# Pair products of a recommendation tower on 64x64 tiles of TensorE's array, with seven packing copies

## The diff under test

In `t_units` a matmul becomes four on quarters of the array: the two pairs of rows of a group (`side`) lie on partitions 0-63 and 64-127, and the field half `c` goes to result partitions 0-63 or 64-127. The 109 result rows become two blocks, 64 and 45, written beside each other in the columns. A unit is four groups of one side, and each step fills two banks; four banks rotate. To this end the host orders the rows of the ids anew. The moments of both field halves therefore already lie on both halves of the partitions: `pack` is seven copies within `tsum`, with no separate `packs`, and `cin` has 6 and 34 terms, all on 128 partitions, where it had 5 and 31. The banks freed hold the first layer's result of one tile, and that layer runs for one tile with 128 columns, not for two with 256. Waits, marks and the order of the tail follow.

```diff
-UNIT = 2
-UNITS = GROUPS // UNIT
+SIDES = 2
+UNIT = 4
+UNITS = GROUPS // UNIT * SIDES
...
-        T_BANKS = 3
+        T_BANKS = 4
...
             def pack(t, n):
-                into = packs
...
-                for c in range(2):
-                    first, second = 32 * 2 * c, 32 * (2 * c + 1)
...
-                    nc.vector.tensor_copy(into[first:first + UPPER, P28:P28 + N28, :],
-                                          tsum[upper, n, other_at:other_at + N28, :])
...
-                for j, (lo, hi) in enumerate(CROSS):
-                    last = nc.vector.tensor_copy(into[32 * j:32 * j + HF, P1:P1 + hi - lo, :],
-                                                 tsum[FIELD0:ROWS, n, HF + lo:HF + hi, :])
-                for dst, src, count in ((HF, TS, HF), (SMALL, TS + HF + SMALL, HF - SMALL), (ONE, TS + ONE, 1)):
-                    last = nc.vector.tensor_copy(tsum[LOW:2 * LOW, n, dst:dst + count, :],
-                                                 tsum[0:LOW, n, src:src + count, :])
+                def move(quadrant, slot, source, field, count, rows=UPPER):
+                    return nc.vector.tensor_copy(tsum[32 * quadrant:32 * quadrant + rows, n, slot:slot + count, :],
+                                tsum[32 * source:32 * source + rows, n, U + field:U + field + count, :])
+                move(FAR[0], U_Z2, 0, HF + FREE, N_Z2)
+                move(NEAR[0], U_Z2, 0, HF, FREE)
+                move(NEAR[1], U_Z2, 2, 0, FREE)
+                move(NEAR[1], U_Z2 + FREE, 2, HF + TALL, HF - TALL)
+                for lo, hi, quadrant, slot in CROSS[1:]:
+                    last = move(quadrant, U_Z1 + slot if slot < N_Z1 else U + ONE, 1, HF + lo, hi - lo, HF)
...
             def unit_out(t, n, u):
-                columns = UNIT * Q
-                src = psum[0:ROWS, u % T_BANKS, 0:columns * 2 * TS].rearrange("p (b s) -> p s b", b=columns)
+                columns = UNIT * SIDES
+                src = psum[:, u % T_BANKS, 0:columns * 2 * TS].rearrange("p (b s) -> p s b", b=columns)
...
             def t_units(t, n, half):
+                phases = UNITS // SIDES
+                for v in range(half * phases // 2, (half + 1) * phases // 2):
...
                     for j in range(UNIT):
-                        g = UNIT * u + j
-                        at = j * Q * 2 * TS
-                        dst = psum[0:ROWS, u % T_BANKS, at:at + Q * 2 * TS]
-                        dst = dst.rearrange("p (q s) -> p q s", q=Q)
-                        for c in range(2):
-                            last = nc.tensor.matmul(dst[:, :, c * TS:(c + 1) * TS], pairs[:, half, g % HALF, c, :],
-                                                    diag[:, g, :, :], start=True, stop=True)
+                        g = UNIT * v + j
+                        at = j * SIDES * 2 * TS
+                        for block, rows in enumerate((slice(0, LOW), slice(LOW, ROWS))):
+                            for side in range(SIDES):
+                                part, quarters = slice(LOW * side, LOW * side + LOW), slice(SIDES * side, SIDES * side + SIDES)
+                                for c in range(2):
+                                    dst = psum[LOW * c:LOW * c + rows.stop - rows.start, (SIDES * v + side) % T_BANKS,
+                                               at:at + SIDES * 2 * TS]
+                                    dst = dst.rearrange("p (q s) -> p q s", q=SIDES)[:, :, block * TS:(block + 1) * TS]
+                                    last = nc.tensor.matmul(dst, pairs[part, half, g % HALF, c, rows],
+                                                            diag[part, g, quarters, :], start=True, stop=True)
+                                if j == UNIT - 1 and block == 1:
+                                    last.then_inc(t_full, 1)
...
             def cin(t, n):
-                terms = [(V_ONE, moments, ONE, 2 * LOW)] + [(V_P1 + a, packed, P1 + a, KP) for a in range(N1S)]
+                terms = [(V_ONE, ONE)] + [(V_Z1 + a, U_Z1 + a) for a in range(N_Z1)] + [(V_Z1 + N_Z1, U + ONE)]
...
-                terms = [(V_OTHER + nu, moments, HF + nu, 2 * LOW) for nu in range(HF)]
-                terms += [(V_OWN + mu - SMALL, moments, mu, 2 * LOW) for mu in range(SMALL, HF)]
-                terms += [(V_P28 + a, packed, P28 + a, KP) for a in range(N28)]
+                terms = [(V_LOW + m, m) for m in range(F)] + [(V_Z2 + a, U_Z2 + a) for a in range(N_Z2)]
...
-            def layer1(i):
+            def layer1(t, n):
...
-                    nc.tensor.matmul(dst, top1d[:, cols], denseT[:, bass.ts(i, 2 * NP)], start=True, stop=False)
+                    nc.tensor.matmul(dst, top1d[:, cols], denseT[:, bass.ts(t, NP)], start=True, stop=False)
...
-                            last = nc.tensor.matmul(dst, top1[:, s, cols], z[:, s, :, :].rearrange("p n b -> p (n b)"),
+                            last = nc.tensor.matmul(dst, top1[:, s, cols], z[:, s, n, :],
```

More of the change, by code:

```diff
@@ L82 @@
 UPPER = CONST + 1 - LOW
-SMALL = 7
 TALL = 10
[L89 to L103, removed]
+U = TS
+FREE, U_Z2 = 5, U + 5
+N_Z2 = HF - FREE
+NEAR, FAR = (0, 3), (1, 2)
+U_Z1, N_Z1 = U + HF, 4
+CROSS = [(0, 4, 1, 0), (4, 8, 2, 0), (8, 12, 3, 0), (12, 13, 3, 4)]
+V_ONE, V_Z1 = 0, 1
+V_LOW = V_Z1 + N_Z1 + 1
+V_Z2 = V_LOW + F
+NV = V_Z2 + N_Z2
 PARTS = 3
@@ L111 @@
 PER_BANK = 5
-MARK_UNITS = (1, 4, 6, 8, 10, 12, 14, 15)
-MARK_TERMS = (6, 12, 18, 24, 30)
+MARK_PHASES = (0, 2, 3, 5, 6, 7)
+MARK_TERMS = (6, 13, 20, 26, 32, 38)
 EARLY, AHEAD = 12, 6
@@ L156, in build @@
         diag = sb("diag", [NP, GROUPS, Q, F + 1])
[L157 to L160, removed]
+        PAIRS_SIZE = 2 * HALF * 2 * ROWS
+        work = sb("work", [NP, PAIRS_SIZE])
+        pairs = work[:, :].rearrange("p (n g c x) -> p n g c x", n=2, g=HALF, c=2)
         t_area = sb("t_area", [NP, 2 * 2 * TS * NP])
@@ L210, in build, with z_ps, h1_ps @@
         dense_raw = part_of_tsum(1, TILES * ND).rearrange("p (t c) -> p t c", c=ND)
[L211 to L215, removed]
+        dense = part_of_tsum(0, TILES * 3 * K).rearrange("p (t c) -> p t c", c=3 * K)
+        top_raw = part_of_tsum(0, N1 + N2)[0:3 * K, :]
+        TOP_AT = MOVED
+        top1_raw, top2_raw = (work[:, TOP_AT + 8 * NP * n:TOP_AT + 8 * NP * (n + 1)].rearrange("p (a x) -> p a x", a=a)
                               for n, a in enumerate((2, N1 // NP)))
-        last_packs = work[:, 0:PACK_SIZE].rearrange("p (s b) -> p s b", s=NPACK)
-        assert PACK_SIZE <= PAIRS_SIZE // 2
+        assert TOP_AT + 16 * NP <= PAIRS_SIZE
         last_h1_hi, last_h1_lo = (part[:, :, :, :].rearrange("p a n b -> p (a n b)") for part in (z_hi, z_lo))
         psum = ctx.enter_context(nc.psum_tensor("psum", [NP, 8, BANK], fp32))
-        T_BANKS = 3
-        z_ps = psum[:, 3, :]
+        T_BANKS = 4
+        def z_ps(t):
+            return psum[:, 1 if isinstance(t, int) and t == TILES - 1 else 5, :]
         def h2_ps(t):
             return psum[:, 7 if isinstance(t, int) and t == TILES - 1 else 6, 0:N2]
-        h1_ps = psum[:, 4:6, :].rearrange("p c (a n b) -> p (c a) n b", n=2, b=NP)
+        def h1_ps(t):
+            return psum[:, 0 if isinstance(t, int) and t == TILES - 1 else 4, :].rearrange("p (a b) -> p a b", b=NP)
         def h1_parts(t):
@@ L266, in build @@
         pairs_ready = sem("pairs_ready")
-        pieces_out, packs_ready = sem("pieces_out"), sem("packs_ready")
-        last_packs_zero = sem("last_packs_zero")
+        banks_zero = sem("banks_zero")
+        packs_ready = sem("packs_ready")
         t_full, t_out = sem("t_full"), sem("t_out")
@@ L289, in build @@
                    [(c, 1, 0, LOW, LOW * c, V_ONE) for c in range(2)]
-                   + [(c, 1, LOW, CONST + 1 - c, 32 * ONE_UPPER[c][0], V_P1 + ONE_UPPER[c][1]) for c in range(2)])]
-        for j, (lo, hi) in enumerate(CROSS):
-            v_jobs.append(([("cross", 0, nu, HF) for nu in range(lo, hi)], [(0, hi - lo, 0, HF, 32 * j, V_P1)]))
+                   + [(c, 1, LOW, CONST + 1 - c, LOW * c, V_Z1 + N_Z1) for c in range(2)])]
+        for lo, hi, quadrant, slot in CROSS:
+            v_jobs.append(([("cross", 0, nu, HF) for nu in range(lo, hi)], [(0, hi - lo, 0, HF, 32 * quadrant, V_Z1 + slot)]))
         JOBS_W1 = len(v_jobs)
@@ L296, in build @@
                 hi = min(lo + 4, HF)
-                at = (32 * 2 * c, V_P28 + lo) if lo < N28 else (32 * (2 * c + 1), V_P28 + NU_LAST)
-                v_jobs.append(([("other", c, nu, CONST + 1) for nu in range(lo, hi)],
-                               [(0, hi - lo, 0, LOW, LOW * c, V_OTHER + lo), (0, hi - lo, LOW, CONST + 1, *at)]))
+                moves = [(0, hi - lo, 0, LOW, LOW * c, V_LOW + HF * (1 - c) + lo)]
+                near, far = max(min(hi, FREE) - lo, 0), max(lo, FREE)
+                if near:
+                    moves.append((0, near, LOW, CONST + 1, 32 * NEAR[c], V_Z2 + lo))
+                if far < hi:
```

(175 more changed lines are left out.)

24 lines of the change are left out of this document (10 added, 14 removed).

## What the kernel has to compute

```python
e = jnp.stack([tbl_f[ids[:, f]] for f in range(26)], axis=1)      # [2048, 26, 32]
x1 = einsum('bik,bjk,hij->bhk', e, e, W1) + b1                    # W1 [128, 26, 26]
x2 = einsum('bik,bjk,hij->bhk', x1, e, W2) + b2                   # W2 [128, 128, 26]
z = sum(concatenate([x1, x2], axis=1), axis=-1)                   # [2048, 256]
h = concatenate([z, dense_ctx], axis=1)                           # dense_ctx [2048, 16]
h = maximum(h @ W_top1 + b_top1, 0)                               # [2048, 512]
h = maximum(h @ W_top2 + b_top2, 0)                               # [2048, 256]
y = h @ W_top3                                                    # [2048, 1]
```

## Where the time went without the edit

| | |
|---|---|
| time, median of 3 runs | 520.94 us (520.73 to 525.14) |
| profiled execution | 518.15 us, span 516.3 us |
| granted TensorE clock, mean | 0.993 |
| TensorE matmul busy | 485.2 us (94%), 5314 instructions |
| VectorE busy | 452.6 us (88%), 1253 instructions |
| GpSimd busy | 374.6 us (73%) |
| ScalarE busy | 259.9 us (50%), 528 instructions |
| chain that ended last | PE 62%, VectorE 18%, issue 8%, GpSimd 5%, DMA 5% |

### Its profile

How to read it: one execution, slowest core, us unless ns; L and a number is a source line. 1 busy time by engine, 2 the same in 40 slices (tenths; PEclk the granted TensorE clock), 3 DMA queues, 4 the chain that set the end, 5 groups by cost and what they waited for, 6 DMA issues and landing times.

```text
span 516.3 us, 13706 instructions
## 1 busy us (share of the span) xinstructions
PE 485.2 (94%) x5314; PEld 477.4 (92%) x5314; DVE 452.6 (88%) x1253; ACT 259.9 (50%) x528; POOL 374.6 (73%) x275
## 2 busy tenths in 40 slices
PE   3999889859799999999999999999999999999987
PEld 3888879859799999999999999999999999999987
DVE  6699989399898989997999899998999899989642
ACT  7967736355535554645454554545364636355401
POOL 5878878858788878887878788887888788850000
PEclk9999999979999999999999999999999999999999
DMA  6630112020201112020202020201111020000000
GB/s 206 171 100 11 22 47 60 12 62 10 52 21 31 41 20 52 10 58 12 58 11 57 10 61 9 56 10 31 40 23 43 12 58 10 9 11 2 1 0 3
DMA packets 14050, 19.58 MB, mean 38 GB/s; under 512 B 5171, under 2 KB 11576, under 8 KB 13886
## 3 DMA queue, kind: packets, MB, share of 16 engines
q0 software_dynamic: 8512, 4.38, 8.1%
q1 hardware_dynamic: 5502, 14.73, 7.9%
HBM read 19.08 MB, written 0.01 MB: 37 GB/s over the span
## 4 chain that ended last, share of the span: by engine, by line
PE 62%; DVE 18%; issue 8%; POOL 5%; DMA 5%; ACT 1%; SPq 0%; DVEq 0%; POOLq 0%; ACTq 0%
PE psum L885 25%; PE psum L907 12%; PE psum L926 10%; DVE work L651 7%; DVE onehot L477 6%; POOL emb L388 5%; PE psum L949 4%; DMA emb<-in_tbl,idx 3%; PE psum L971 3%; PE psum L901 2%; PE psum L838 2%; DMA t_area<-in_L_rec_W 2%; PE psum L859 2%; DVE embT L633 2%; DVE ids_left L472 1%
## 5 line engine op out<-in xcount | busy, mean ns | idle before, releaser
L388 POOL DMA_INDIRECT emb<-in_tbl,idx x266 | 371.9, 1398 | 87.2 <-issue 59.0
L885 PE MATMUL psum<-diag,work 128*109 128x108 f32 x2048 | 208.4, 261 | 10.1 <-DVE work L651 7.8
L885 PEld LDWEIGHTS psum<-diag,work 128*109 128x109 f32 x2048 | 202.5, 177 | 11.0 <-DVE work L651 8.5
L755 ACT COPY t_area<-psum 109x432 f32<-109x432 f32 x256 | 132.8, 520 | 122.6 <-PE psum L885 120.9
L651 DVE TENSOR_TENSOR work<-embT 128x32 f32<-128x32 f32 (+12 forms) x416 | 129.3, 384 | 0.0
L739 ACT COPY diag<-embT 32x416 f32<-32x416 f32 x128 | 69.9, 546 | 28.5 <-DVE embT L633 26.9
L907 PE MATMUL psum<-t_area,v 128*128 128x128 f32 x608 | 70.5, 275 | 0.0
L907 PEld LDWEIGHTS psum<-t_area,v 128*128 128x128 f32 x608 | 69.2, 192 | 0.0
L926 PE MATMUL psum<-table_parts,onehot 125*128 125x96 bf16 x1350 | 62.2, 206 | 5.8 <-DVE onehot L477 4.0
L926 PEld LDWEIGHTS psum<-table_parts,onehot 125*128 125x128 bf16 x1350 | 59.9, 98 | 7.2 <-DVE onehot L477 5.4
L477 DVE TENSOR_SCALAR onehot<-ids_left 125x1280 bf16<-125x1280 bf16 (+1 forms) x150 | 58.0, 457 | 0.5
(11 more groups left out here) (103 smaller groups left out, 455.4 us busy)
## 6 DMA issues: line engine op xcount, KB each, us to landing
ids_all<-in_short_ids SPq DMA_DIRECT2D x15, 625.0 KB
emb<-in_tbl,idx POOLq DMA_INDIRECT x266, 3.1
t_area<-in_L_rec_W SPq DMA_DIRECT2D x1, 1664.0 KB, 8.0
work<-in_W_top SPq DMA_DIRECT2D x2, 512.0 KB, 11.9
onehot<-in_tbl SPq DMA_DIRECT2D x5, 156.2 KB
onehot<-in_tbl SPq DMA_DIRECT2D x5, 125.0 KB
t_area<-in_L_rec_W SPq DMA_DIRECT2D x1, 338.0 KB, 3.6
idx<-in_ids SPq DMA_DIRECT2D x4, 52.0 KB, 1.9
```

What stands on the lines that cost most here:

```text
L388: eng.indirect_dma_start(emb[n][:, f * K:(f + 1) * K], None, tables[f], bass.IndirectOffsetOnAxis(ap=idx[:, t * F + f:t * F + f + 1], axis=0),
L755: nc.scalar.copy(dst, src).then_inc(t_out, 1)
L885: last = nc.tensor.matmul(dst[:, :, c * TS:(c + 1) * TS], pairs[:, half, g % HALF, c, :], diag[:, g, :, :], start=True, stop=True)
```

## Forecast, written ahead of the run

TensorE was taken to bound the kernel, VectorE close behind. Per tile, 3.9 us less in pair products, plus 0.9 for second-order sums and 0.6 for the first layer: net 2.4, times 16, 38 us, so 482 us, range 452 to 558.

## Timing with the edit

Slower: a run takes 5.5% more time than it did.

The changed kernel takes 553.31 us (median of 10 runs, 546.95 to 558.15); beside it the kernel before took 521.11 us. The ratio is 1.055, 95% interval 1.050 to 1.060: 5.5% slower. Some executions of a kernel fall in a second, slower state, so the ratios, and the microseconds that this document calls lost, gained or given back, go by the mean of the other executions, which is 550.0 us here and 521.5 us before: a loss of some 28 us. The time lies inside the range that was given, on the side that was not forecast.

The account below looks back on a forecast made before the run.

Parts of the forecast that it names:

- The pair products: TensorE's 128 matmuls a tile, split into 512 on array quarters: about 12.5 us falls to 8.6, paced by ScalarE's evictions.
- That rival: In TensorE's quartered fp32 matmuls only two overlap: 13.4 us a tile for 12.5, ending at 560 us; slower by over 1%: 0.32.
- The step: First dense layer on TensorE, run per tile with 128 columns: nothing to 1.5 us more a tile, 0.6 taken.
- the upper bound: First dense layer on TensorE: 1.5 us more a tile if each instruction keeps its spacing despite half the columns.
- The second-order sums: TensorE's sums grow from 36 to 40 terms: eight more instructions at 0.116 us, plus 0.9 us a tile.
- VectorE's relief: VectorE loses ten of seventeen packing copies, about 5 us a tile; this only lets TensorE's gain through.

## Looking back

### Why the prediction was wrong

**The main cause.** The forecast was 482 us, a gain of 38; the kernel took 553.31 (ratio 1.055), a loss of some 28. What was left out of the sum is the code. Quartering the pair products, with the terms added beside it, takes TensorE from 5,314 to 11,810 matmul instructions, and a pass of its two-tile loop from about 1,300 matmul and load instructions to 2,900. The old loop stayed loaded; the new one was fetched anew in each pass (from 220 to 430 us, inside the loop, 45 packets of instructions, none before; 99 and 22 in all), and TensorE stood still, up to 3.5 us at a time, at the branch back and inside the pair products. With a loop of one tile, every matmul, order and wait the same, one packet came in that stretch and 42 in all, and the changed kernel took 515.95 us, 1.1% less than the kernel before: some 35 us were late code and what followed from it. With the two-tile loop written out instead, so that no branch leads back, it took 531.14 us (median of four runs), and about 24 of the 35 came back. The page "Advanced Engine Details and Errata" of the Trainium skill (ISA Cache) gives TensorE 128 KB for instructions, in lines of 16 KB or 256 instructions; by estimate from that, 2,048 instructions fit. The traces agree with it, as a loop of 1,450 matmul and load instructions stays loaded and one of 2,900 does not, though no run here places the limit more closely.

**The pair products came out at the size that was forecast, but not by its mechanism.** The forecast gave them 8.6 us a tile in place of 12.5, with the stream of matmuls at 6 to 7 us and ScalarE's 16 evictions setting the pace. In the kernel with the one-tile loop the pieces of one tile, from 301.83 to 318.29 us, add up to about 9.0 us: 2.1, 2.15, 1.05, 2.6 and 1.1; those of the next tile add up to 8.2. But it was the stream itself that took this long, 512 instructions at 0.015 to 0.018 us: from 165 to 455 us, some eleven tiles, TensorE waited for evictions 2.0 us in all, and ScalarE waited 65.1 us for pair products. That 8.6 fits so closely is luck in part. The fear that an fp32 matmul's two instructions would let only two quarters overlap did not come true: that meant 0.026 us an instruction, and 128 of them took 1.91 us, 0.015 each. That rival's 560 us is close to the measured time by accident; its mechanism played no part.

**The first layer was mis-sized.** The step said 0 to 1.5 us more a tile, with 0.6 taken. It is 1.4 to 1.8: four blocks of seven instructions take 3.46 us for one tile (308.25 to 311.71 in the kernel with the one-tile loop), where before 3.37 us (312.58 to 315.95) served two. Done alone to the kernel before, this split cost some 23 us, 4.5%, or 1.4 us a tile. An instruction on 128 columns cost nearly what one on 256 did, and the upper bound, drawn from just such a spacing in the second-order sums, was the right term.

**The second-order sums** were sized rightly: 80 instructions take 9.02 us (292.81 to 301.83), 0.113 each, so the eight added ones cost 0.9 us.

**The sum, put right.** The pair products of the kernel before took 12.3 us a tile, 128 at 0.096. So minus 3.3 to 4.1, plus 0.9, plus 1.8: a tile should be 0.6 to 1.4 us shorter. Loaded code gave 26.4 and 27.1 us a tile where the kernel before took 29.3 and 26.8, or 1.3 less: within that. Over sixteen tiles this would be some 20 us, 4%, but the kernel with the one-tile loop gained only 1.1%. Its profile has the gain in the loop, nine tiles in 239.0 us (186.71 to 425.73) against 250.8 before (185.34 to 436.12), and loses most of it behind: 88.1 us from there to the end, against 80.2. TensorE's waits for "issue" among the written-out tiles there are 4.4 us, and none before; what the rest is was not tested. So the change as it stands is worth little over 1% even with its loop loaded, not 7%: the added work gives back over half of what the quartering saves, what lies behind the loop takes most of the rest, and in the two-tile loop the fetching turned it into a loss.

**VectorE's relief did not decide the time.** Its busy time fell by 76.5 us (452.6 to 376.1), close to the 5 us a tile of the forecast, and the kernel got slower all the same: TensorE bounds it. Whether the 26.4 to 27.1 us a tile of the one-tile loop need this relief was not tested; before, VectorE was busy for 28.66 and 24.04 us of two tiles.

**The clock followed the stops.** In the tile with the branch back the granted clock was 0.90. It was still 1.00 while TensorE stood for 3.5 us, 0.69 in the next 3.5 us and 0.50, the lower of its two levels (1.2 and 2.4 GHz), in the stretch where 48 look-ups took 4.02 us; the same 48 took 2.24 us a tile later, at 1.00. With the one-tile loop the clock was 1.00 in the loop. This is part of the 35 us, not a cause of its own.

### What to carry to other kernels

Count the instructions of an engine's loop before splitting its work finer: the gain of quarter-size matmuls is real (12.3 to 8.2 or 9.0 us a tile here), but only while the loop's code stays loaded, and a loop body cut in half by picking buffers at run time gave back some 35 us. Idle time labelled "issue", together with a jump in the packets of the instruction queue, above all packets that keep coming inside a loop, is the sign to look for; a wait put down to an engine should be checked against the place of what was really needed in that engine's order. And before an instruction's columns are halved, read what a row of that width takes: here 128 columns took nearly as long as 256.

### What the runs showed of the hardware

- Pieces on different 64x64 quarters run at the same time, more than three of the four by estimate, although each fp32 matmul is two instructions on the same quarter: 0.015 to 0.018 us from one to the next, against 0.096 us for a full-size instruction with twice the columns.
- Fetching all of a program's code cost nothing measurable at 0.096 us an instruction (42 packets, ratio 0.998) and some 11 us at 0.015 us (93 packets); a branch back to code that is no longer loaded stopped TensorE for 3.0 to 3.5 us, four times.
- A 16 KB packet of instructions started no sooner than 3.0 us after the one before it in the changed kernel's trace; 128 pair products and their loads, which are 256 instructions, last 1.91 us.
- The page "Runtime: NRT & Kernel Launch" of the Trainium skill (Instruction fetch mechanics) calls the cost of crossing a 16 KiB block of instructions "mostly hidden". The kernel before with its loop written out agrees; the changed kernel written out, with 10.0 us of "issue" from 165 to 455 us, does not.
- An instruction of the first layer stands 0.11 us from the next with 128 columns and 0.12 us with 256. What sets that floor was not tested; the weights are 128 columns in both.
